# Stage one of an attention block: a chunk's last products issued behind the next chunk's transposes, and the next chunk's rows normalised ahead of v's evictions

## The chip, the cores and the metric

The kernel runs on one core of a Trainium2 chip. The metric is the device time of one execution in microseconds (us), as the median of several runs; lower is better. The engines are TensorE (PE in the profile, PEld its weight loads), VectorE (DVE), ScalarE (ACT) and GpSimd (POOL). SyncE (SP) issues most of the DMAs. Each engine works through its own instruction stream in the order written, and the streams meet at semaphores.

## What is computed

A layer norm without gain, an attention of 16 heads in which each query sees its 64 best keys by an index score and a window of 128, and a small feed-forward part of 64 units; all of it is added to x. Cut to what matters:

```python
xn = (x - mean(x)) / sqrt(var(x) + 1e-5)              # x: 4 x 2048 rows of 256
q, k, v = xn @ wq.T + bq, xn @ wk.T + bk, xn @ wv.T + bv
q_idx, k_idx = xn @ wqi.T + bqi, xn[:, :1920] @ wki.T + bki
top = top_k(relu(q_idx @ k_idx.T), 64)                # per query row
attn = softmax([q . k[top], q . k[1920:]] / 4) @ [v[top], v[1920:]] @ wo.T + bo
s = xn @ Win + bin                                    # 64 units
g = sum_h relu(s * W1[:, h] + b1[:, h]) * W2[:, h] + b2   # 16 inner units each
out = x + attn + g @ Wout + bout
```

## The kernel before

The program has two stages. **Stage one** (`phase_one`) takes the 8192 rows in 16 chunks of 512 (k = 0 to 15, each with four tiles of 128 rows) and writes q and k (each as three bf16 parts), v, the index projections and the residual with the feed-forward part (`residual`) to DRAM. **Stage two** (`phase_two`) does scores, softmax and values, with the top-64 selection of later rows beside it.

In a chunk of stage one the engines go through these steps:

- TensorE (`block_of` at L859): two transposed halves of the normalised rows (`xT0`, `xT1`, L864), s (L870), q and k in two halves each (L878), v in two halves (L887), the index projection (L894), sums of squares for a bound (`norms`, L903), g from the hidden units (L912), and last the product with Wout (`ffn0`, `ffn1`, L920). Each result goes to one of seven PSUM banks, in the order of the list `OUTS` (L394), round robin; `bank_free` waits until the result seven places earlier has been drained by ScalarE or VectorE.
- ScalarE (L637): copies xT to SBUF (L640), evicts s (L642), for each half of q and k evicts the first bf16 part and the squares (L653, L656, L658) and makes two of the eight pieces of the hidden units (L662). Then the square root for the next chunk's normalisation (`std`, L668), the index projection (L673) and g (`gT`, L677).
- VectorE (L763): for each half of q and k the rest behind the first part (L773); after q the moments of the next chunk's rows (`take_moments`: L725, L729, L732); v's halves with their bias (L785); between them the next chunk's rows normalised (`normalise`: L737, L740, which ends in `xn_ready`); the maximum of `norms` (L795, L798); last the product with Wout added into `res` (L804).
- GpSimd (L581): first x plus bias into `res` (L591, one instruction over all four tiles, once x has been loaded and the previous `res` has been stored), then the second and third bf16 part of each half of q and k (L598, L600).
- SP (L510): a chunk's early loads for stage two where there are some, then the load of x for the chunk after the next (L541, behind `res_ready` and `xn_ready`), the stores of q's and k's parts (L546, each behind its third part), of v (L550), of the index projection (L553) and of `res` (L555). `parts` is one buffer: ScalarE's first eviction of q in chunk k+1 waits for all four stores of chunk k (`parts_stored`, L651), and `res` is one buffer too.

Beside this, stage one already does pieces of stage two, in numbered slots, eight points to a chunk from chunk 2 on (`beside`, `drain_early`): window scores of the first query chunk (TensorE L271, VectorE L286) in slots 6 to 16 and 21 to 25, index scores (TensorE L320, drained by ScalarE L328) in slots 17 to 20, 27 to 30, 45 to 48, 62 to 65, 79 to 82 and 96 to 99, and the top-64 selection of four tiles on VectorE (L345 and L347 in turn, then L353), one operation in each slot from 21 to 96, that is from point 5 of chunk 4 to point 0 of chunk 14. They share one PSUM bank (`misc`), so each of them waits until the one before it has been drained. What SP loads early: the queries of the first chunk at k = 2 (L307), a query tile's index rows at k = 4, 5, 8, 10 and 13 (L227; at k = 5 the second pair waits for the index scores of slot 30, which is point 6 of chunk 5), the shift rows at k = 5 (L263), the keys of a head group at k = 6 and 8 (L248), its values at k = 7 and 9 (L256), and a transposed mask at k = 7, 9, 11 and 14 (L335). GpSimd loads the window keys at k = 2 (L311). The tile `keys` is also the scratch space of stage one, so x, the rests and the hidden units carry its name in the profile.

Of the kernel before, what the change touches and what calls it, by code (L numbers as in the profile page):

```python
# [384 lines left out]
def phase_one(nc, select, x_rows, wq, bq, wk, bk, wv, bv, wo, bo, wqi, bqi, wki, bki, Win, bin_, W1, b1, W2, b2,  # L385
# [16 lines left out]
    DVE_FREES = ["q0", "q1", "k0", "k1", "v0", "v1", "norms", "ffn0", "ffn1"]  # L402

    with ExitStack() as ctx:
# [80 lines left out]
        def filled(name, k):  # L485

            return k * len(OUTS) + NAMES.index(name) + 1

# [4 lines left out]
        def dve_count(name, k):  # L493
            return len(DVE_FREES) * (k + 1) + DVE_FREES.index(name) + 1

        @block.sync
        def _(sp):
# [11 lines left out]
            sp.dma_start(x_in[:, 1], x_rows[bass.ds(STAGE_ONE[1] * CHUNK, CHUNK)].rearrange("(t p) d -> p t d", p=P)).then_inc(x_loaded[1], 16)  # L509
            def block_of(k, m, u):  # L510
# [43 lines left out]
                sp.wait_ge(dve_freed, dve_count("ffn1", k))  # L554
                sp.dma_start(residual[rows_k].rearrange("(t p) d -> p t d", p=P), res[:, :, :])\  # L555
                    .then_inc(res_stored, 16)

            for k in range(CHUNKS):
                block_of(k, k // 2, k % 2)

# [8 lines left out]
        def _(pool):  # L569
# [11 lines left out]
            def block_of(k, m, u):  # L581
# [3 lines left out]
                if k == FIRST_SLOT:  # L585
# [98 lines left out]
        def _(dve):  # L684
# [78 lines left out]
            def block_of(k, m, u):  # L763
# [16 lines left out]
                for c in range(2):  # L780
# [9 lines left out]
                    if c == 0:  # L790
                        normalise(k + 1, 1 - u)
# [577 lines left out]
```

## Time and profile before

| | us |
|---|---|
| median of three runs | 3046.05 |
| lowest and highest run | 3039.10, 3046.14 |
| the profiled execution, device time | 3044.01 |
| the same, span of the profile | 3041.8 |
| stage one ends, and stage two starts, in the span at about | 454 |

Busy time over the whole span: TensorE 2924.4 us (96%), VectorE 2695.1 (89%), ScalarE 2348.6 (77%), GpSimd 323.9 (11%). The mean granted clock of TensorE is 0.994 of full speed. These shares are those of stage two above all, which fills 85% of the span; the change touches stage one alone, so stage one has to be read chunk by chunk. A matmul in fp32 is recorded as two instructions, and the end of a matmul is modelled.

### The profile page before, as it was taken

Reading aid. Unit: us, or ns where it says so; the run is one execution under the profiler, and the core shown is the slowest. Engines: PE = TensorE matmul, PEld = TensorE weight load, DVE = VectorE, ACT = ScalarE, POOL = GpSimd, SP = SyncE. Lnnn points to the kernel's source line nnn. Section 1 sums busy time; section 2 is a strip of 40 time slices with the busy share of each in tenths; the row PEclk is TensorE's granted clock in tenths of the full one; section 3 lists DMA queues with packets and bytes.
Section 4 is the critical chain, followed back from the end, with each engine's and each line's share of the span. In section 5 each row is a group of like instructions: output and inputs, shape, how many; then the busy total and the mean of one; then the engine's idle time right before and its main releaser. Section 6 shows DMA issues by size and latency. Waiting matters only on the chain.

```text
span 3041.8 us, 102307 instructions
## 1 busy us (share of the span) xinstructions
PE 2924.4 (96%) x47064; PEld 1080.2 (36%) x47064; DVE 2695.1 (89%) x2541; ACT 2348.6 (77%) x2607; POOL 323.9 (11%) x453
## 2 busy tenths in 40 slices
PE   6888988999999999999999999999999999999998
PEld 3444442333333333333333333333333333333332
DVE  4499967999999999999999999999999999999600
ACT  3545557888888888888888878888888888888886
POOL 3323333000000121000000220000002210000000
PEclk9999999999999999999999999999999999999999
DMA  3657446120212352211113440212123512021100
GB/s 111 159 144 179 138 150 89 16 52 17 52 29 47 73 89 39 42 24 38 38 36 63 73 84 18 45 18 52 29 56 66 90 38 46 18 42 26 23 16 9
DMA packets 284947, 180.38 MB, mean 59 GB/s; under 512 B 179315, under 2 KB 274326, under 8 KB 284502
## 3 DMA queue, kind: packets, MB, share of 16 engines
q1 hardware_dynamic: 268246, 139.97, 21.8%
q0 software_dynamic: 14368, 33.38, 5.8%
q8 instruction: 380, 6.23, 0.9%
q14 instruction: 65, 0.53, 0.1%
q10 hardware_dynamic: 1888, 0.28, 0.1%
HBM read 86.26 MB, written 55.05 MB: 46 GB/s over the span
## 4 chain that ended last, share of the span: by engine, by line
DVE 50%; PE 33%; issue 2%; ACT 0%; DVEq 0%; ACTq 0%
DVE index_scores L347 22%; DVE top L345 21%; PE scores L1309 12%; PE outs L1260 11%; PE scores L1217 4%; DVE maxima L286 4%; PE misc L1240 2%; DVE left_out L353 1%; PE scores L1204 1%; PE misc L1225 1%; PE misc L1231 1%; PE misc L271 0%; DVE normed L1113 0%; ACT probs L1096 0%; DVE shift_rest L295 0%
## 5 line engine op out<-in xcount | busy, mean ns | idle before, releaser
L1096 ACT ACTIVATE probs<-scores 128x1024 f32<-128x1024 f32 x2048 | 1980.5, 1024 | 404.2 <-PE scores L1309 402.4
L345 DVE MAX8 top<-index_scores 128x8 f32<-128x1920 f32 x512 | 1104.5, 2157 | 11.0 <-issue 0.7
L347 DVE MATCH_REPLACE8 index_scores<-top,index_scores 128x1920 f32<-128x1920 f32 x512 | 1097.0, 2143 | 0.0
L1309 PE MATMUL scores<-queries,keys 99*32 99x512 bf16 x16384 | 1074.0, 382 | 0.0
L1260 PE MATMUL outs<-probs,v_sb 128*17 128x512 f32 x8192 | 1063.1, 593 | 6.3 <-issue 4.7
L1309 PEld LDWEIGHTS scores<-queries,keys 99*32 99x32 bf16 x16384 | 350.5, 96 | 476.8 <-issue 252.6
L1217 PE MATMUL scores<-masks,exclude_diag 32*32 32x512 bf16 x15360 | 422.0, 386 | 9.8 <-issue 9.8
L1217 PEld LDWEIGHTS scores<-masks,exclude_diag 32*32 32x32 bf16 x15360 | 133.9, 88 | 557.7 <-ACT probs L1096 446.7
L1260 PEld LDWEIGHTS outs<-probs,v_sb 128*17 128x17 f32 x8192 | 216.3, 98 | 249.6 <-ACT probs L1096 31.9
L286 DVE TENSOR_REDUCE maxima<-misc 128x4 f32<-128x512 f32 x256 | 173.4, 677 | 34.7 <-PE misc L271 32.9
L271 PEld LDWEIGHTS misc<-window_keys,queries 96*32 96x32 bf16 (+1 forms) x3904 | 79.9, 95 | 199.1 <-issue 131.8
L1078 ACT ACTIVATE index_scores<-scores 128x960 f32<-128x960 f32 x116 | 112.6, 970 | 39.9 <-PE scores L1204 39.9
L1111 DVE RECIPROCAL inverse<-misc 128x16 f32<-128x16 f32 x64 | 15.7, 245 | 131.8 <-PE misc L1225 131.8
L271 PE MATMUL misc<-window_keys,queries 96*32 96x128 bf16 (+1 forms) x3904 | 102.3, 219 | 28.7 <-DVE maxima L286 23.2
L1204 PE MATMUL scores<-index_k,index_q 64*128 64x480 f32 x464 | 124.8, 615 | 0.0
L232 POOL DMA_DIRECT2D index_k<-index_qk x8 | 4.2, 527 | 1073.8 <-PE scores L1204 1065.7
L878 PE MATMUL bank<-xnT,wT 128*128 128x512 f32 x256 | 118.2, 605 | 0.0
L256 POOL DMA_DIRECT2D v_sb<-values x182 | 96.2, 537 | 140.2 <-DMA v_sb<-values 85.6
L248 POOL DMA_DIRECT2D keys<-k_parts x84 | 44.3, 529 | 534.0 <-DMA keys<-k_parts 275.8
L662 ACT ACTIVATE keys<-sT,b_c,w_c 128x512 f32<-128x512 f32 x128 | 97.4, 819 | 0.0
L353 DVE TENSOR_SCALAR left_out<-index_scores 128x1920 bf16<-128x1920 f32 x64 | 74.2, 1159 | 2.1
L600 POOL TENSOR_TENSOR parts<-keys,parts 128x512 bf16<-128x512 f32 x64 | 74.1, 1158 | 5.1
(104 smaller groups left out, 1329.1 us busy)
## 6 DMA issues: line engine op xcount, KB each, us to landing
queries<-q_parts SPq DMA_DIRECT2D x96, 256.0 KB, 4.2
keys<-k_parts POOLq DMA_DIRECT2D x84, 256.0 KB, 4.7
q_parts<-parts SPq DMA_DIRECT2D x32, 384.0 KB, 3.3
k_parts<-parts SPq DMA_DIRECT2D x32, 384.0 KB, 2.8
keys<-in_L_attn_x_dram SPq DMA_DIRECT2D x18, 512.0 KB, 3.9
values<-v_out SPq DMA_DIRECT2D x16, 544.0 KB, 5.1
residual<-res SPq DMA_DIRECT2D x16, 512.0 KB, 3.2
y<-residual SPq DMA_DIRECT2D x16, 512.0 KB, 4.6
```

Of the source, the lines that this page charges most:

```text
L271: mm = self.nc.tensor.matmul(self.misc[c:c + width, j * WINDOW:(j + 1) * WINDOW], queries[0:STACK, 4 * q + j, t * P + c:t * P + c + width] ...
L286: self.nc.vector.reduce_max(self.maxima[:, t, 4 * q:4 * q + 4], self.misc[:, :].rearrange("p (h w) -> p h w", h=4), mybir.AxisListType.X). ...
L345: self.nc.vector.max(self.top8[:, :], self.index_scores[p][:, :]).then_inc(self.topk_step, 1)
L347: self.nc.vector.match_replace(self.index_scores[p][:, :], self.top8[:, :], self.index_scores[p][:, :], -1.0)\
L353: self.nc.vector.tensor_scalar(self.left_out[:, :], self.index_scores[p][:, :], 0.0, None, mybir.AluOpType.is_ge)\
L878: mm = nc.tensor.matmul(out_bank(f"{name}{o}")[:, :], wT[:, i, c, o * P:(o + 1) * P], xnT[:, c], start=c == 0, stop=c == CC - 1)
L1078: nc.scalar.activation(select.index_scores[p][:, :].rearrange("p (a c) -> p a c", a=2)[:, :, i * PIECE:(i + 1) * PIECE], scores[:, buf * 2 ...
L1096: nc.scalar.activation(probs[s % 2][:, 2 * h:2 * h + 2], scores[:, buf * 2 * CHUNK:(buf + 1) * 2 * CHUNK] .rearrange("p (a s) -> p a s", a ...
L1204: mm = nc.tensor.matmul(score_bank(turn, half)[:, 0:PIECE], select.index_q[p][rows, :], select.index_k[rows, i * PIECE:(i + 1) * PIECE], s ...
L1217: nc.tensor.matmul(score_bank(turns_before(n, s) + j // 2, j % 2)[to, :], exclude_diag[at, at], masks[u][at, tile, :], start=True, stop=False)
L1260: mm = nc.tensor.matmul(outs[32 * j:32 * j + V_COLS, :], v_sb[:, q, j, kt * V_COLS:(kt + 1) * V_COLS], probs[s % 2][:, j], start=kt == 0, ...
L1309: mm = nc.tensor.matmul(score_bank(turn, j)[c * BLOCK:(c + 1) * BLOCK, :], keys[0:ROWS, head, at:at + BLOCK], queries[u][0:ROWS, head, :], ...
```

## The change

Three orders change, and with them the bookkeeping of counts and banks; no arithmetic is added or left out.

- On TensorE the product with Wout for chunk k (`fill_ffn`) is issued in chunk k+1, behind its transposes and ahead of its s; the last one follows the loop. `OUTS` has `ffn0` and `ffn1` behind `xT1`, so the seven banks are dealt out differently: the transposes now take the banks that k's halves left, and `ffn0` and `ffn1` those of v's halves.
- On VectorE the addition into `res` (`add_ffn`) moves to the head of chunk k+1, behind its point 0, and `normalise` moves from behind v's first half to right behind k's second half. ScalarE's square root moves from behind the last hidden unit to behind those of k's first half.
- Since `res` is finished later, SP stores it in chunk k+1 (`store_residual`), behind that chunk's early loads and mask. The load of x and GpSimd's x plus bias move behind the parts of q, ahead of those of k.

```diff
-    OUTS = [("xT0", "act"), ("xT1", "act"), ("s", "act"), ("q0", "dve"), ("q1", "dve"), ("k0", "dve"),
-            ("k1", "dve"), ("v0", "dve"), ("v1", "dve"), ("index", "act"), ("norms", "dve"), ("g", "act"),
-            ("ffn0", "dve"), ("ffn1", "dve")]
+    OUTS = [("xT0", "act"), ("xT1", "act"), ("ffn0", "dve"), ("ffn1", "dve"), ("s", "act"), ("q0", "dve"),
+            ("q1", "dve"), ("k0", "dve"), ("k1", "dve"), ("v0", "dve"), ("v1", "dve"), ("index", "act"),
+            ("norms", "dve"), ("g", "act")]
+    LATE = 2
...
+            def store_residual(k):
+
+                sp.wait_ge(dve_freed, dve_count("ffn1", k + 1))
+                rows_k = bass.ds(STAGE_ONE[k] * CHUNK, CHUNK)
+                sp.dma_start(residual[rows_k].rearrange("(t p) d -> p t d", p=P), res[:, :, :])\
+                    .then_inc(res_stored, 16)
...
                 if k in TURNS:
                     select.turn_mask(sp, TURNS.index(k), select.first_masks)
-                sp.wait_ge(res_ready, k + 1)
-                sp.wait_ge(xn_ready, k + 1)
-                after = STAGE_ONE[(k + 2) % CHUNKS]
-                sp.dma_start(x_in[:, u], x_rows[bass.ds(after * CHUNK, CHUNK)].rearrange("(t p) d -> p t d", p=P))\
-                    .then_inc(x_loaded[u], 16)
+                if k > 0:
+                    store_residual(k - 1)
                 for i, dst in enumerate((q_parts, k_parts)):
+                    if i == 1:
+                        sp.wait_ge(res_ready, k + 1)
+                        sp.wait_ge(xn_ready, k + 1)
+                        after = STAGE_ONE[(k + 2) % CHUNKS]
+                        sp.dma_start(x_in[:, u], x_rows[bass.ds(after * CHUNK, CHUNK)].rearrange("(t p) d -> p t d", p=P))\
+                            .then_inc(x_loaded[u], 16)
...
-                sp.wait_ge(dve_freed, dve_count("ffn1", k))
-                sp.dma_start(residual[rows_k].rearrange("(t p) d -> p t d", p=P), res[:, :, :])\
-                    .then_inc(res_stored, 16)
...
-                pool.wait_ge(x_loaded[u], 16 * (m + 1))
-                pool.wait_ge(res_stored, 16 * (k + 1))
-                nc.gpsimd.tensor_tensor(res[:, :, :], x_in[:, u],
-                                        bo_b[:, :].unsqueeze(1).to_broadcast([P, TILES, DIM]), ALU.add)\
-                    .then_inc(res_ready, 1)
                 for i in range(2):
+                    if i == 1:
+                        pool.wait_ge(x_loaded[u], 16 * (m + 1))
+                        pool.wait_ge(res_stored, 16 * (k + 1))
+                        nc.gpsimd.tensor_tensor(res[:, :, :], x_in[:, u],
+                                                bo_b[:, :].unsqueeze(1).to_broadcast([P, TILES, DIM]), ALU.add)\
+                            .then_inc(res_ready, 1)
...
+                        if i == 1 and c == 0:
+                            act.wait_ge(norm_step, 4 * (k + 1) + 3)
+                            nc.scalar.activation(std[:, :], var_eps[:, :], ACT.Sqrt).then_inc(std_ready, 1)
                         beside(k, 1 + 2 * i + c)
                 h.then_inc(hidden_ready, 1)
-
-                act.wait_ge(norm_step, 4 * (k + 1) + 3)
-                nc.scalar.activation(std[:, :], var_eps[:, :], ACT.Sqrt).then_inc(std_ready, 1)
...
             def block_of(k, m, u):
                 drain_early(k, 0)
                 beside(k, 0)
+                if k > 0:
+                    add_ffn(k)
...
                         take_moments(k + 1, 1 - u, m + u + 1)
+                    else:
+                        normalise(k + 1, 1 - u)
...
-                    if c == 0:
-                        normalise(k + 1, 1 - u)
                     beside(k, 5 + c)
...
                     tr.then_inc(pe_out, 1)
+                if k > 0:
+                    fill_ffn(k)
                 pe.wait_ge(act_freed, act_count("xT1", k))
                 bank_free("s", k)
```

`fill_ffn(k)` waits for `gT` of the chunk before and then holds the two groups of L920 as they were; `add_ffn(k)` holds the two additions of L804 as they were, with the wait on `res_ready` of the chunk before. `filled` and `dve_count` are shifted by two to match.

## Rows read from the trace of the kernel before

**Rows 1.** Windows by chunk: stretch, length, busy time (instructions) by engine, clock, DMA share, GB/s.
```profile
58.57:80.90 22.33, 20.80 (x77) 11.07 (x76) 10.37 (x24) 13.39 (x23) 12.92 (x15) 1.00 0.56 154
...
155.63:408.53 252.90, 225.64 (x784) 110.62 (x783) 244.37 (x343) 135.58 (x224) 85.32 (x82) 0.99 0.60 154
...
301.16:327.29 26.13, 23.41 (x81) 11.75 (x82) 25.95 (x37) 14.53 (x24) 9.40 (x9) 1.00 0.42 133
```
**Rows 2.** Timeline, chunk 0 to 1: start, length, engine, line, operation [idle before <-releaser].
```profile
48.50 3.65 PE L912 MATMUL bank<-keys,w_diag 128*64 128x512 f32 x16
52.94 2.00 PE L920 MATMUL bank<-wout,gT 128*128 128x256 f32 x8 [0.79 <-ACT gT L677]
54.77 1.04 PE L864 MATMUL bank<-ident,xn 128*128 128x128 f32 x8
56.55 0.70 PE L870 MATMUL bank<-xnT,win 128*128 128x512 f32 x1 [0.74 <-ACT xnT L640]
```
**Rows 3.** Timeline, chunk 2: the early loads, and the first matmuls that need them.
```profile
74.78 3.50 POOL L311 DMA_DIRECT2D window_keys<-k_parts  x6 [2.99 <-DMA k_parts<-parts]
...
78.02 0.36 SPq L555 DMA_DIRECT2D residual<-res  x1
78.42 3.94 SPq L307 DMA_DIRECT2D queries<-q_parts  x6
...
96.73 0.58 PE L271 MATMUL misc<-window_keys,queries 96*128 96x128 bf16 x4 [5.55 <-issue]
```
**Rows 4.** Waits, VectorE alone, 155.63 to 408.53: total, times, longest.
```profile
DVE keys L773 <- ACT squares L656: 3.5, 2, 1.9
DVE res L804 <- PE bank L920: 2.1, 2, 1.9
```
**Rows 5.** Timeline, chunk 5 and the start of chunk 6.
```profile
180.80 0.17 DVE L732 TENSOR_SCALAR var_eps<-mean_var 128x4 f32<-128x4 f32 x1
...
184.20 2.90 SPq L227 DMA_DIRECT2D index_q<-index_qk  x4
...
184.91 1.07 PE L320 MATMUL misc<-index_k,index_q 64*128 64x480 f32 x2
...
188.86 2.44 SPq L546 DMA_DIRECT2D k_parts<-parts  x2
...
195.27 2.15 DVE L345 MAX8 top<-index_scores 128x8 f32<-128x1920 f32 x1
...
199.99 0.69 ACT L653 ACTIVATE parts<-bank,bq_c 128x512 bf16<-128x512 f32 x1 [1.08 <-PE bank L878]
...
201.29 0.75 DVE L773 SCALAR_TENSOR_TENSOR keys<-bank,bq_c,parts 128x512 f32<-128x512 f32 x1 [1.61 <-ACT squares L656]
```
**Rows 6.** GpSimd's groups, 55 to 452: busy, mean ns | idle before <-releaser.
```profile
L600 POOL TENSOR_TENSOR parts<-keys,parts 128x512 bf16<-128x512 f32 x60 | 69.5, 1158 | 4.8
L598 POOL CAST parts<-keys 128x512 bf16<-128x512 f32 x60 | 36.5, 609 | 54.8 <-DVE keys L773 54.8
L591 POOL TENSOR_TENSOR res<-keys,bo_b 128x1024 f32<-128x1024 f32 x15 | 35.4, 2362 | 179.0 <-DMA residual<-res 179.0
```
**Rows 7.** The tile residual, 58 to 450: from issue to landing.
```profile
DMA to landing us min/median/max: 2.9/3.2/5.7
```
**Rows 8.** DMA issues in 200 to 210, while the keys load: KB each, median us to landing.
```profile
keys<-in_L_attn_x_dram SPq DMA_DIRECT2D x1, 512.0 KB, 10.6
```
**Rows 9.** Windows around the end of chunk 7's v, columns as in rows 1.
```profile
232.00:234.00 2.00, 0.98 (x5) 0.53 (x3) 1.93 (x10) 1.50 (x4) 0.00 (x0) 1.00 0.98 182
...
236.00:238.00 2.00, 2.00 (x3) 0.97 (x4) 2.00 (x3) 0.57 (x1) 1.06 (x2) 0.50 1.09 385
```
**Rows 10.** Timeline: normalising beside GpSimd's third part, and without it.
```profile
48.49 2.08 DVE L740 TENSOR_SCALAR xn<-keys,mean_var,rstd 128x256 f32<-128x256 f32 x4
...
187.19 1.38 DVE L740 TENSOR_SCALAR xn<-keys,mean_var,rstd 128x256 f32<-128x256 f32 x4
```
**Rows 11.** Timeline, chunk 13 to 14.
```profile
400.14 0.66 PE L864 MATMUL bank<-ident,xn 128*128 128x128 f32 x4 [2.00 <-DVE v_out L785]
```

More of the change, by code:

```diff
@@ L401, in phase_one @@
     ACT_FREES = ["xT0", "xT1", "s", "index", "g"]
-    DVE_FREES = ["q0", "q1", "k0", "k1", "v0", "v1", "norms", "ffn0", "ffn1"]
+    DVE_FREES = ["ffn0", "ffn1", "q0", "q1", "k0", "k1", "v0", "v1", "norms"]
     with ExitStack() as ctx:
@@ L485, in filled @@
         def filled(name, k):
-            return k * len(OUTS) + NAMES.index(name) + 1
+            at = k * len(OUTS) + NAMES.index(name)
+            skipped = 0 if at < LATE else LATE if k < CHUNKS else 2 * LATE
+            return at + 1 - skipped
         def act_count(name, k):
@@ L493, in dve_count @@
         def dve_count(name, k):
-            return len(DVE_FREES) * (k + 1) + DVE_FREES.index(name) + 1
+            return len(DVE_FREES) * (k + 1) + DVE_FREES.index(name) + 1 - LATE
         @block.sync
@@ L553, in block_of @@
                 sp.dma_start(index_qk[:, rows_k], i_out[:, :]).then_inc(i_stored, 16)
-                sp.wait_ge(dve_freed, dve_count("ffn1", k))
-                sp.dma_start(residual[rows_k].rearrange("(t p) d -> p t d", p=P), res[:, :, :])\
-                    .then_inc(res_stored, 16)
             for k in range(CHUNKS):
                 block_of(k, k // 2, k % 2)
+            store_residual(CHUNKS - 1)
             sp.wait_ge(parts_stored, 64 * (CHUNKS + 1))
@@ L761, in beside, with add_ffn @@
                     select.topk_op(dve, g, g % 2, r, (select.misc_drained, pro_job("index", g, 3) + 1))
+            def add_ffn(k):
+                for c in range(2):
+                    dve.wait_ge(pe_out, filled(f"ffn{c}", k))
+                    if c == 0:
+                        dve.wait_ge(res_ready, k)
+                    part = res[:, 2 * c:2 * c + 2]
+                    nc.vector.tensor_tensor(part, out_bank(f"ffn{c}")[:, :].rearrange("p (t d) -> p t d", t=2),
+                                            part, ALU.add).then_inc(dve_freed, 1)
             def block_of(k, m, u):
@@ L798, in block_of @@
                 nc.vector.tensor_tensor(norm_max[:, :], norm_max[:, :], norm_now[:, :], ALU.max).then_inc(max_kept, 1)
-                for c in range(2):
-                    dve.wait_ge(pe_out, filled(f"ffn{c}", k))
-                    if c == 0:
-                        dve.wait_ge(res_ready, k + 1)
-                    part = res[:, 2 * c:2 * c + 2]
-                    nc.vector.tensor_tensor(part, out_bank(f"ffn{c}")[:, :].rearrange("p (t d) -> p t d", t=2),
-                                            part, ALU.add).then_inc(dve_freed, 1)
                 beside(k, 7)
@@ L809, in _ @@
                 block_of(k, k // 2, k % 2)
+            add_ffn(CHUNKS)
             dve.wait_ge(setup_pe, 2)
@@ L857, in beside, with fill_ffn @@
                         select.turn_maxima(select.misc_filled)
+            def fill_ffn(k):
+                pe.wait_ge(act_freed, act_count("g", k - 1))
+                for o in range(2):
+                    bank_free(f"ffn{o}", k)
+                    for j in range(2):
+                        t = 2 * o + j
+                        mm = nc.tensor.matmul(out_bank(f"ffn{o}")[:, j * DIM:(j + 1) * DIM],
+                                              gT[:, t * P:(t + 1) * P], wout[:, :], start=True, stop=True)
+                    mm.then_inc(pe_out, 1)
             def block_of(k, m, u):
@@ L882, in block_of @@
                 for o in range(2):
-                    bank_free(f"v{o}", k)
+                    if k > 0:
+                        bank_free(f"v{o}", k)
                     for j in range(2):
@@ L914, in block_of @@
                 mm.then_inc(pe_out, 1)
-                pe.wait_ge(act_freed, act_count("g", k))
-                for o in range(2):
-                    bank_free(f"ffn{o}", k)
-                    for j in range(2):
-                        t = 2 * o + j
-                        mm = nc.tensor.matmul(out_bank(f"ffn{o}")[:, j * DIM:(j + 1) * DIM],
-                                              gT[:, t * P:(t + 1) * P], wout[:, :], start=True, stop=True)
-                    mm.then_inc(pe_out, 1)
             for k in range(CHUNKS):
                 block_of(k, k // 2, k % 2)
+            fill_ffn(CHUNKS)
             pe.wait_ge(max_kept, CHUNKS)
```

## Prediction, made before the changed kernel was run

> **What bounds the kernel now.** I read the windows by chunk first, because the shares of the whole page are those of stage two. Stage one has two regimes [rows 1]. In chunk 1 the period is 22.33 us and VectorE is busy for only 10.37 of it: TensorE sets the pace, and its 20.80 us are modelled ends without its short stalls. In chunk 10 the period is 26.13 us and VectorE is busy for 25.95: there VectorE does eight top-64 operations beside its own work and sets the pace. This second regime runs from 155.63 to 408.53, with 244.37 of 252.90 us busy. So the change can gain a full TensorE stall at boundaries outside that stretch, and inside it only what VectorE idles; its listed waits are 3.5 + 2.1 us and single ones up to 1.9 [rows 4].
>
> Next I read the timeline at a boundary [rows 2]. From the end of g's matmuls (48.50 + 3.65 = 52.15) to the first matmul of s (56.55) pass 4.40 us, in which TensorE waits 0.79 for gT and 0.74 for the copies of xT.
>
> I give positions in the time of the trace before, and call "lead" how much earlier the changed kernel gets there.
>
> **One boundary.** With the transposes (1.04) while ScalarE makes gT, and the product with Wout (2.00) while it copies xT, both waits have cover. Where nothing is waited for, the groups overlap by 0.17 (52.94 + 2.00 against 54.77), so each hidden wait returns its 0.75 and some 0.2 more: 1.9 us per boundary, at least 1.5 [rows 2]. If the cover were gone the two waits would be back, no more. VectorE's addition and GpSimd's work here have slack of several us.
>
> **Chunks 0 to 2.** Two boundaries are worth 3.8 us to TensorE, but it then runs into a load: it waits 5.55 us for the queries and window keys of the first chunk, until 96.73 [rows 3]. So the lead behind this point is that of the load. The load is issued by GpSimd at 74.78, when chunk 1's parts have landed, and by SP at 78.42, behind the residual store at 78.02. In the changed kernel SP no longer waits for that residual, so the queries go out as soon as the parts have landed. These come 1.9 us earlier by the boundary and about 1 later because GpSimd now puts its 2.36 us of x plus bias between q's and k's parts, part of which fills a gap [rows 6]. That gives 73.9 against 78.42, a lead of 4.5 at the issue. The engines of the DMA are full from about 76 us on, so the transfer does not simply shift: I take a lead of 3.3 (from 1.0, the lead of the window keys alone, to 4.5). TensorE gets there 3.8 earlier and waits as long as before or longer, so its clock should fall as it does now. The residual of chunk 1 lands behind the queries; GpSimd's k parts of chunk 2 follow it, with some 3 to 4 us to spare.
>
> **Boundaries 2 to 3 and 3 to 4:** 1.9 each, 3.8 together. The lead at the start of the top-64 stretch is 3.3 + 3.8 = 7.1 us.
>
> **Chunk 5: the moved store meets a wait.** SP stores the residual of chunk 4 now behind the early loads of chunk 5. These are twelve shift rows and then the index rows at 184.20, of which the last pair waits for slot 30's matmuls (184.91 + 1.07) [rows 5]. Before, the store was long done, and all of q's and k's stores went out by 191.3. Now a chain hangs on this wait: residual store, its landing (3.2, between 2.9 and 5.7 [rows 7]), x plus bias (2.36), two times two instructions of k's parts (2 x 1.8 = 3.6 [rows 6]), k's last store and its landing (taken as 3.2), then ScalarE's eviction and square of chunk 6's q (1.3, from 199.99 to VectorE's 201.29). Slot 30 itself comes later relative to VectorE: ScalarE's square root stands ahead of k's second half and of the drains of slots 27 and 28, and its input var_eps is ready only at 180.97 [rows 5]. I put the end of slot 30 at 187.3, an estimate between 185 (no effect, VectorE's small lead) and 188.5. Then: 187.3 + 1.4 for the issue of the pair = 188.7, + 3.2 + 2.4 + 3.6 + 3.2 + 1.3 = 202.4. VectorE takes the rest of q at 201.29 before, after 1.61 of idling. So this place costs 1.1 us against before, where without the chain VectorE would have gained its idle time. TensorE now stands still for 3 us or more between index scores of chunk 5, and may fall to its lower level; I add 0.9. Together -2.0 (from +3, no chain and no idling, to -5).
>
> **Chunks 6 to 9.** In chunks 6 and 8 the residual store stands behind six key loads. A load issued right behind them took 10.6 us to land [rows 8]. By the same chain k's parts of chunk 6 land about 1.6 us before VectorE is through with its top-64 operations, those of chunk 8 some 5 us before. Chunks 7 and 9 (values, then the mask) have more room. Cost taken: 0, to -4. In chunk 7 the square root again holds back a drain of index scores (slot 45), so TensorE idles some 4 us at the end of v; before it had 0.98 of 2.00 us busy in 232 to 234, and a granted clock of 0.50 in 236 to 238 [rows 9], that is the lower level of 1.2 GHz. The idle time of 1.9 [rows 4] that VectorE has at the start of chunk 8 stays, I take it: 0, between +1.9 and -2.
>
> **Normalising beside GpSimd.** The four operations take 2.08 us beside GpSimd's third part and 1.38 without [rows 10]. In the top-64 stretch GpSimd was idle when they ran; now they come right behind k's second half, and GpSimd has been made later. Mostly one top-64 operation (2.15 [rows 5]) still stands between. I take one collision in all: -0.7, bounds 0 and 9 x 0.7 = 6.3.
>
> The Trainium skill, "SBUF — State Buffer", section "SBUF: two separate sides", has a rule that speaks against this change: GpSimd and a VectorE operation in a two-port mode hold a shared port pair in turn, and "the other fully blocks" for a whole instruction. By it the sum would be that of the third rival below; the 0.7 us above are of the kind it describes.
>
> **Chunk 13 to 14 and 14 to 15.** Before, the second transpose waits 2.00 for v's drain [rows 11]; now the second product with Wout does, and the copy of xT no longer follows it: +0.5. The boundary 14 to 15 is outside the top-64 stretch: +1.9. The last chunk has no transposes behind it: 0.
>
> **Sum:** 3.3 + 3.8 - 2.0 + 0 - 0.7 + 0.5 + 1.9 = 6.8, about 7 us. Stage two starts earlier by that and is the same. Against the profiled execution's 3044.0 that is 3037.0; the median of the runs shown is 2.0 above that execution, so **3039.0** on the scale of the median.
>
> **Rivals.**
>
> 1. *The chain through the residual store does not bite.* For it: GpSimd waits 179 us for that store now and is only 11% busy, so much of the chain may be slack. Then VectorE's 5.6 us of waiting [rows 4] mostly goes: 3.3 + 3.8 + 5.6 + 0.5 + 1.9 = 15, 3031. Against it: the sum above misses VectorE's time of before by 1.1 us in chunk 5 even with quick landings. Chance 0.20.
> 2. *The loads of chunk 2 eat the first boundaries.* If the queue of transfers is what ends at 96.73, the lead there is 1.0: a gain of 4.5, 3041.5. For it: the DMA engines are full; against it: the residual's 512 KB are out of the way. Chance 0.12.
> 3. *Normalising collides in every chunk of the stretch.* At 0.7 in nine chunks the gain is 6.8 + 0.7 - 6.3 = 1.2, 3045; if VectorE stood still for a whole x plus bias (2.36) in each, the loss would be 21 and the time 3060. For it: the 2.08 [rows 10]; against it: GpSimd is through with k's last part in 1.8 us, less than the top-64 operation ahead. Chance 0.10.
> 4. *Slower:* the residual store behind the early loads makes `parts` the bound at q of chunks 6 to 9. Price: landing 10.6 instead of 3.2 is 7.4 us, in chunks 6 and 8, and some 8 us of value issues plus the mask in chunks 7 and 9. It decides from the point where k's last store lands after VectorE's point 0 and the addition of the next chunk. Missing by 4.5 us in each of four chunks costs 18: 3046 + 11 = 3057. Against it: the margins above. Chance 0.08.
> 5. *That the boundary keeps its stall* would need gT or xT to be later than the work put in front; the rows exclude more than a tenth of a us each.
>
> **How the numbers follow.** The forecast has chance 0.50, with its own range 3034 to 3044. The range for 8 in 10 runs from 3031 (rival 1) to 3047 (rival 3's first price, and the forecast with the bad ends of chunk 5 and of chunks 6 to 9). About 0.3%, some 9 us, can be told from no change. Faster by more than that, under 3037: rival 1 and about a quarter of the forecast, 0.34. Slower by more: rival 4 and the far end of rival 3, 0.08. Within: 0.58.
>
> **What would show each step.** The timeline at a boundary should have transposes, product with Wout and s without a wait, g's end to s in 2.5 us. The first window scores should start near 93.4 (96.73 - 3.3), with a wait of 5 to 6 us. At k = 5 the residual store should be issued near 181.6 in the new trace (188.7 - 7.1), and VectorE should wait 3 us or more for q's squares in chunk 6. `xn` at 1.38 in the stretch speaks against rival 3, and no wait for squares in chunks 7 to 10 against rival 4. Stage one should end near 447. Waits of VectorE in the stretch under 2 us in all would prove the forecast wrong, as would a lead that shrinks by more than 5 us between 155 and 408.

## Result and the profile after

| | before | changed |
|---|---|---|
| median, us (20 runs each) | 3041.53 (3038.64 to 3046.14) | 3047.31 (3044.74 to 3051.18) |
| ratio, 95% interval | | 1.0018, 1.0012 to 1.0024 |
| profiled execution, us / span | 3044.01 / 3041.8 | 3051.18 / 3049.0 |
| stage two begins (first memset of `outs`) | 454.27 | 459.60 |

The change costs 5.5 us, where a gain of 7 was forecast. In the traces stage one ends 5.3 us later, although its first eviction of s comes 2.80 us earlier (32.21 against 35.01). The stage-two lengths of all traces below lie between 2584.6 and 2589.4 us (2587.5 before, 2589.4 changed), with no pattern by edit, so I read stage one alone. A trace is one execution: that of the changed kernel is the slowest of its twenty, 3.9 us above their median, and that of the kernel before 2.5 above its own. So the traces tell where time goes, and the ratios what it comes to.

The windows by chunk of the changed kernel, chunks 1 to 7, each from one eviction of s (ScalarE's sT) to the next. The columns are those of [rows 1]: length, busy time of TensorE, its weight loads, VectorE, ScalarE and GpSimd, then clock, DMA share and GB/s.

```profile
52.66:73.11 20.45, 20.45 (x77) 11.05 (x76) 11.40 (x24) 13.28 (x23) 12.52 (x15) 1.00 0.56 168
73.11:104.57 31.46, 23.88 (x88) 12.17 (x87) 10.05 (x24) 13.27 (x22) 9.60 (x10) 0.84 0.92 173
104.57:132.80 28.23, 24.73 (x112) 12.78 (x110) 16.34 (x32) 13.28 (x23) 10.39 (x11) 0.94 0.48 145
132.80:161.15 28.35, 26.96 (x104) 12.53 (x102) 19.42 (x32) 15.22 (x27) 9.30 (x9) 1.00 0.39 122
161.15:195.79 34.64, 29.83 (x95) 13.96 (x93) 31.93 (x46) 15.56 (x27) 9.15 (x9) 0.90 0.19 61
195.79:223.46 27.67, 22.54 (x77) 11.57 (x76) 21.56 (x32) 13.29 (x22) 10.43 (x10) 0.94 0.89 191
223.46:253.67 30.21, 25.65 (x83) 12.07 (x83) 30.04 (x37) 14.99 (x26) 9.37 (x9) 0.94 0.74 190
```

The same view of the kernel before, chunks 3 to 7:

```profile
112.06:138.14 26.08, 23.28 (x112) 12.53 (x110) 15.01 (x32) 13.39 (x23) 10.42 (x11) 1.00 0.48 147
138.14:168.82 30.68, 27.20 (x104) 12.61 (x102) 18.50 (x32) 15.43 (x26) 9.39 (x9) 1.00 0.39 121
168.82:198.23 29.41, 26.86 (x95) 12.49 (x93) 28.91 (x44) 15.46 (x27) 9.42 (x9) 1.00 0.38 104
198.23:221.50 23.27, 21.02 (x77) 11.05 (x76) 21.52 (x33) 13.49 (x22) 9.34 (x9) 1.00 1.02 208
221.50:250.60 29.10, 25.92 (x83) 12.01 (x82) 28.65 (x40) 15.10 (x25) 9.37 (x9) 0.94 0.63 176
```

Chunk 1 is 1.9 us shorter than in [rows 1], with TensorE busy all through. Chunks 3 and 4 together are the same (56.58 against 56.76): 3 lost 2.2 and 4 won 2.3. Chunk 5 lost 5.2 and chunk 6 4.4; these two are where the lead went. In both the granted clock fell against the kernel before (0.90 and 0.94 against 1.00), as it did in chunk 3 (0.94 against 1.00).

**The boundary** is as meant. Timeline of the changed kernel, chunk 0 to 1 (start, length, engine, line), against [rows 2]: transposes, product with Wout and s follow one another without a wait, from g's end at 48.12 to s at 50.74.

```profile
47.52 0.60 PE L945 MATMUL bank<-keys,w_diag 128*64 128x512 f32 x2
48.05 1.09 PE L894 MATMUL bank<-ident,xn 128*128 128x128 f32 x8
48.98 1.92 PE L885 MATMUL bank<-wout,gT 128*128 128x256 f32 x8
50.74 1.88 PE L902 MATMUL bank<-xnT,win 128*128 128x512 f32 x4
```

**Chunk 2**, against [rows 3]: the loads leave at 69.93 and 70.28, and the first window scores start at 90.97, 5.8 us earlier. Of this 4.1 is not the change. The first eviction of s is 2.80 earlier, from work ahead of the loop that the change does not touch, and in chunk 0 the products of q and k take 7.03 us in place of 8.31, a further 1.28; the traces of e3 and e12, in which the product with Wout stands where it stood before, also have a chunk 0 of 22.4 and 22.3 us and not 23.6. What is left is 1.7 us. From chunk 1's eviction of s to the window scores pass 38.3 us, where 38.2 passed before: at this load the lead is that of the one boundary ahead of it.

```profile
69.93 2.40 POOL L311 DMA_DIRECT2D window_keys<-k_parts  x4 [3.02 <-DMA k_parts<-parts]
70.28 1.97 SPq L307 DMA_DIRECT2D queries<-q_parts  x2
...
90.97 0.58 PE L271 MATMUL misc<-window_keys,queries 96*128 96x128 bf16 x4 [7.58 <-issue]
```

**Chunk 3.** The four normalising operations take 3.19 us, where 1.38 is their time without company [rows 10]. They run beside GpSimd's parts of k, which its sum of x and bias has pushed back, and VectorE's maximum and with it TensorE wait behind them (`...` stands for lines left out):

```profile
113.08 2.36 POOL L605 TENSOR_TENSOR res<-keys,bo_b 128x1024 f32<-128x1024 f32 x1
...
116.07 1.16 POOL L613 TENSOR_TENSOR parts<-keys,parts 128x512 bf16<-128x512 f32 x1
116.37 3.19 DVE L753 TENSOR_SCALAR xn<-keys,mean_var,rstd 128x256 f32<-128x256 f32 x4
...
119.47 0.68 DVE L286 TENSOR_REDUCE maxima<-misc 128x4 f32<-128x512 f32 x1
...
120.21 0.40 PE L271 MATMUL misc<-window_keys,queries 96*128 96x128 bf16 x4 [2.22 <-DVE maxima L286]
```

**Chunk 5 and the start of 6**, against [rows 5]:

```profile
174.33 0.17 DVE L745 TENSOR_SCALAR var_eps<-mean_var 128x4 f32<-128x4 f32 x1
...
174.53 0.20 ACT L679 ACTIVATE std<-var_eps 128x4 f32<-128x4 f32 x1 [3.53 <-DVE var_eps L745]
...
175.25 1.96 PE L320 MATMUL misc<-index_k,index_q 64*128 64x480 f32 x2 [3.00 <-ACT index_scores L328]
...
184.35 1.07 PE L320 MATMUL misc<-index_k,index_q 64*128 64x480 f32 x2
...
186.58 0.59 SPq L518 DMA_DIRECT2D residual<-res  x1
...
190.02 2.37 POOL L605 TENSOR_TENSOR res<-keys,bo_b 128x1024 f32<-128x1024 f32 x1 [17.66 <-DMA residual<-res]
...
194.20 2.15 SPq L560 DMA_DIRECT2D k_parts<-parts  x2
...
200.46 0.69 ACT L666 ACTIVATE parts<-bank,bq_c 128x512 bf16<-128x512 f32 x1 [3.99 <-DMA k_parts<-parts]
201.76 0.75 DVE L798 SCALAR_TENSOR_TENSOR keys<-bank,bq_c,parts 128x512 f32<-128x512 f32 x1 [7.00 <-ACT squares L669]
```

Two chains can be read here. ScalarE stands 3.53 us before the square root, because VectorE has the variance ready only behind a top-64 operation (MATCH_REPLACE8, 170.43 to 172.57) and the moments; the drain of an index piece is queued behind it, TensorE waits 3.00 for that drain, and its next pieces run at 1.96 us where the same two take 1.07. Then the residual store, behind the wait for slot 30 (184.35), GpSimd's sum, k's parts, and VectorE's 7.00 us of waiting for q's squares. Not all of the 7.00 is this chain's: in e6 below, where the store leaves early and ScalarE has no wait for k's parts, VectorE still waits 4.09 there, for TensorE, which chunk 5 has made late:

```profile
199.58 0.75 DVE L800 SCALAR_TENSOR_TENSOR keys<-bank,bq_c,parts 128x512 f32<-128x512 f32 x1 [4.09 <-ACT squares L671]
```

### The profile page after: what moved, and what is told of

Its sections match the earlier page's. It is cut to its first block, busy times and chain, and to the rows that moved or that the text cites. A ratio compares the mean times of both kernels' runs of the same rounds, so it can differ in the third digit from the quotient of the medians.

```text
span 3049.0 us, 102307 instructions
## 1 busy us (share of the span) xinstructions
PE 2927.8 (96%) x47064; PEld 1081.2 (35%) x47064; DVE 2707.4 (89%) x2541; ACT 2347.0 (77%) x2607; POOL 324.9 (11%) x453
## 4 chain that ended last, share of the span: by engine, by line
DVE 50%; PE 33%; issue 2%; ACT 0%; DVEq 0%; ACTq 0%
DVE index_scores L347 22%; DVE top L345 21%; PE scores L1335 12%; PE outs L1286 11%; PE scores L1243 4%; DVE maxima L286 4%; PE misc L1266 2%; DVE left_out L353 1%; PE scores L1230 1%; PE misc L1251 1%; PE misc L1257 1%; PE misc L271 0%; DVE normed L1139 0%; ACT probs L1122 0%; DVE shift_rest L295 0%
```

## Experiments

Each was measured beside the kernel before; the ratio is the one to rely on, since the median of before moved between 3042.99 and 3044.75 from one set of runs to the next. "Chunk 5" and the like are periods from one eviction of s to the next. The expectations weigh three theories: the collision (normalising beside GpSimd), the square root (ScalarE waits for the variance) and the residual store (it stands behind SyncE's early loads).

| run | median us | ratio, 95% interval |
|---|---|---|
| e1 late products alone | 3045.94 | 1.0001, 0.9991 to 1.0012 |
| e2 e1 + square root early | 3048.47 | 1.0009, 0.9997 to 1.0020 |
| e3 root and normalisation moved, alone | 3053.21 | 1.0026, 1.0016 to 1.0036 |
| e4 changed, store ahead of loads from chunk 3 | 3052.45 | 1.0024, 1.0014 to 1.0034 |
| e5 e1 + store first from chunk 5 | 3034.80 | 0.9968, 0.9955 to 0.9980 |
| e6 changed + store first from chunk 5 | 3045.31 | 1.0003, 0.9994 to 1.0013 |
| e7 e5, sum of x and bias behind k's parts | 3051.00 | 1.0025, 1.0013 to 1.0036 |
| e8 changed, short GpSimd | 3035.51 | 0.9966, 0.9954 to 0.9978 |
| e9 e5 + square root early | 3043.72 | 0.9999, 0.9991 to 1.0008 |
| e10 e6, square root behind the drain | 3043.95 | 0.9998, 0.9990 to 1.0007 |
| e11 e6, square root behind k's second half | 3040.11 | 0.9984, 0.9975 to 0.9994 |
| e12 before, sum and load of x between q and k | 3047.67 | 1.0016, 1.0005 to 1.0026 |

**e1, e2, e3: the two halves of the change.** e1 takes back the square root (first half of the cut) and the normalisation (second half); e2 takes back the normalisation alone; e3 is the kernel before with both moved as in the changed kernel and nothing else:

```diff
-                        if i == 1 and c == 0:
-                            act.wait_ge(norm_step, 4 * (k + 1) + 3)
-                            nc.scalar.activation(std[:, :], var_eps[:, :], ACT.Sqrt).then_inc(std_ready, 1)
...
+                act.wait_ge(norm_step, 4 * (k + 1) + 3)
+                nc.scalar.activation(std[:, :], var_eps[:, :], ACT.Sqrt).then_inc(std_ready, 1)
...
-                    else:
-                        normalise(k + 1, 1 - u)
...
+                    if c == 0:
+                        normalise(k + 1, 1 - u)
```

> Of the change, only the late products are kept (with the additions to the residual tile, its store and the sum of x and bias where they stand in the changed kernel); the square root goes back behind hidden and the normalisation back behind the first eviction of v. Collision theory (the normalisation right behind k runs beside GpSimd's copies and subtractions, and each takes longer): the trace loses the operations of normalising above 1.5 us, chunk 3 keeps its lead, and the time is 3036 to 3040 us, below the kernel before (3041.5). Square-root theory (ScalarE waits for the variance ahead of k's second half, TensorE idles behind it): the same time, since both are undone, but the waits of 3.5 and 2.4 us ahead of the square root go while the normalisation was not the matter; the next run tells the two apart. Residual-store theory (the store stands behind SyncE's early loads, the sum of x and bias and with it k's parts come late): it is still there, so the time stays at 3045 to 3048 and the wait of 7 us for q's squares in chunk 6 stays.

> As the changed kernel, but the normalisation alone goes back behind the first eviction of v; the square root stays behind k's first half on ScalarE. Collision theory: the same as the run with both undone, within 1 us, 3036 to 3040 us. Square-root theory: the gain is not there, 3044 to 3047 us, and ScalarE's wait of 3.5 us ahead of chunk 5's square root stays with the 3 us of TensorE behind it. Residual-store theory: 3045 to 3048 here and in the run with both undone.

> The other half alone: the kernel before, with its square root moved behind k's first half and its normalisation right behind k; last products, residual store and sum of x and bias where they were. Collision theory: in this kernel GpSimd's sum of x and bias stands ahead of q's parts and not between q's and k's, so it is further from the normalisation; the parts of k still collide, one to three chunks pay 1 to 2 us, and TensorE may start its transposes sooner, 3041 to 3045 us. Square-root theory: 3044 to 3048 us, with ScalarE's wait ahead of the square root in chunks 5, 7 and 9. Residual-store theory: no change against the kernel before, 3041 to 3042 us.

No theory held alone. In total e1 lies where the residual-store theory had it, and e1 and e2 are not told apart (1.0001 and 1.0009, with intervals that overlap); the chunks show all three. Chunk 5 takes 29.41 us before and 28.58 in e1, but 34.40 in e2 and 35.01 in e3: wherever the square root is early, 5.6 to 5.8 us more. Chunk 3 takes 24.49 in e1 and e2, but 28.23 in the changed kernel and 27.87 in e3 (26.08 before): wherever the normalisation is right behind k. And e1 still loses 8.4 us in chunk 6 (31.71 against 23.27): GpSimd waits 11.6 and 8.7 us for the residual store, ScalarE 5.02 for k's parts. e3 is slower than any theory had it; it has the costs and none of the gain.

**e4, e5, e6: the residual store ahead of SyncE's early loads.**

```diff
+                if k > BESIDE:
+                    store_residual(k - 1)
                 if k == BESIDE:
                     sp.wait_ge(i_stored, 16 * (BESIDE + 1))
...
-                if k > 0:
+                if 0 < k <= BESIDE:
                     store_residual(k - 1)
```

BESIDE is 4. e4 has FIRST_SLOT, which is 2, in both places, so that the early store starts at chunk 3; e5 also has the edit of e1.

> As the changed kernel, but from chunk 3 on SyncE stores the last chunk's residual tile at the head of its chunk, ahead of the early loads and their waits. Residual-store theory: the store of chunk 5 leaves near 179 us in place of 186.6, GpSimd's wait of 17.7 us shrinks under 10, the wait of 7 us for q's squares in chunk 6 goes, and so does the collision of left_out with the late sum; 3040 to 3043 us. Collision and square-root theories: these waits go too, but the lead is lost elsewhere, above all in chunks 3, 5 and 7, which do not depend on the store; 3044 to 3047 us.

> The run with the late products alone, and SyncE's store of the last residual tile put at the head of its chunk from chunk 5 on (chunk 4's loads of the index queries keep their place ahead of it). Residual-store theory, for chunks 6 to 10: in the run with the late products alone these took 31.7, 25.2, 29.3, 24.3 and 27.0 us, 8.4 more than before, with GpSimd's waits of 11.6 and 8.7 us for the store and a wait of 5.0 us of ScalarE for k's parts. With the store early these waits go, most of the 8 us comes back, and the time is 3036 to 3040 us. If what costs there is the order of the sum of x and bias on GpSimd, not the store, under 2 us come back: 3043 to 3046.

> The changed kernel with the same early store from chunk 5 on. The store ahead of chunk 4's loads cost 7 us in the run before this one (period of chunk 4 35.1 against 28.4), and chunks 5 and 6 together took 57.8 in place of 62.3. Residual-store theory: chunk 4 is back at 28.4, the 4.5 us of chunks 5 and 6 stay, 3041 to 3044 us. Square-root theory: chunk 5 still takes 34 to 35 us against 29.4 before, so it stays at least 4 us above the run with late products and early store.

e4 missed: it gained nothing on the changed kernel (1.0024 and 1.0018, with intervals that overlap). In chunk 4 the store, which waits for VectorE's additions, now stood ahead of the loads of the index queries. Timeline of e4, TensorE at the first index pieces; the chunk took 35.1 us in place of 28.4:

```profile
140.05 1.94 PE L320 MATMUL misc<-index_k,index_q 64*128 64x480 f32 x2 [4.16 <-issue]
```

With the store first only from chunk 5 on, chunk 6 takes 23.00 us in e6 (27.67 in the changed kernel) and chunks 6 to 8 76.9 in e5 (86.2 in e1). In ratio the store is worth 0.0033 or 10 us between e1 and e5, 0.0015 or 4.6 us between the changed kernel and e6; e6 lies just above its expected range. e5 beats both kernels and its own expectation: 10 us (0.32%) below before, 15 below the changed one. Chunk 5 of e6 kept its 34.6, as the square-root theory had it.

**e9: the square root alone, on e5.**

```diff
+                        if i == 1 and c == 0:
+                            act.wait_ge(norm_step, 4 * (k + 1) + 3)
+                            nc.scalar.activation(std[:, :], var_eps[:, :], ACT.Sqrt).then_inc(std_ready, 1)
                         beside(k, 1 + 2 * i + c)
```

> The run that beats both kernels (late products, early store from chunk 5, normalisation behind v, square root behind hidden: 3034.8 us), with the square root alone back behind k's first half on ScalarE. Square-root theory: ScalarE waits 3.5 us for the variance in chunk 5, TensorE's next index piece waits for its drain, the clock falls, and chunk 5 takes 34 to 35 us in place of 28.6; chunk 7 takes 30 to 31 in place of 25.0 unless the lower speed before it gives some back; in all 3040 to 3045 us. Collision theory: the normalisation does not stand behind k, so the time stays within 1.5 us of 3034.8.

Windows of chunks 5, 6, 7, first e5, then e9:

```profile
161.89:190.47 28.58, 26.57 (x95) 12.47 (x93) 28.11 (x42) 15.58 (x26) 9.40 (x9) 1.00 0.37 109
190.47:215.68 25.21, 22.17 (x77) 12.32 (x76) 25.04 (x37) 13.52 (x22) 9.41 (x9) 0.93 1.01 193
215.68:240.66 24.98, 23.92 (x83) 11.50 (x82) 24.81 (x37) 14.91 (x26) 9.41 (x9) 1.00 0.80 195
```

```profile
159.24:193.97 34.73, 29.73 (x95) 13.97 (x93) 32.01 (x46) 15.58 (x26) 9.38 (x9) 0.90 0.30 89
193.97:217.00 23.03, 20.64 (x77) 11.07 (x77) 19.81 (x32) 13.41 (x22) 9.41 (x9) 1.00 1.03 226
217.00:248.09 31.09, 26.32 (x83) 12.24 (x82) 30.89 (x39) 15.02 (x25) 9.38 (x9) 0.89 0.64 157
```

One instruction moved: 6.2 us more in chunk 5, 2.2 less in 6, 6.1 more in 7, together 10.1, and 0.0031 (9.4 us) in the ratio. This is the square-root theory's price where the store is early. It and the store's price overlap and can't be added: with the store late the same root costs 0.0008, 2.4 us (e1 to e2), and with the root early the store is worth 4.6 us and not 10.

**e10, e11: where the root could stand.** In e10 it changes places with `beside(k, 1 + 2 * i + c)`; in e11 its condition is `i == 1 and c == 1` and it stands ahead of the last pair of hidden. Both keep the normalisation right behind k.

> The changed kernel with the early store from chunk 5 (3045.3 us), and on ScalarE the square root behind the drain of the index piece that stands there, not ahead of it; one instruction and its wait change places with another. Square-root theory, if TensorE's wait for the drain and the clock are what costs: chunk 5 falls from 34.6 to 29 to 31 us, chunk 7 from 31.1 to 26 to 28, in all 3037 to 3040 us. If the cost is that ScalarE takes up k's second half late: nothing changes, 3045.

> As the run before this one, but the square root stands behind both evictions of k's second half, ahead of the last two hidden operations; the normalisation stays right behind k on VectorE. Square-root theory: the variance has long been there when ScalarE comes to it, so ScalarE waits under 0.5 us for it in every chunk, the index drain is not held, and chunks 5 and 7 take 28 to 30 and 25 to 27 us; 3036 to 3039 us. VectorE meets the root 0.2 us behind k's second squares, at no price. Collision theory: what stays above 3034.8 us is the normalisation beside GpSimd's sum and parts, 1 to 2 us in chunks 3 and 4.

e10 missed for the square-root theory: chunk 5 took 36.1 us, chunk 7 31.9. Its second line held: ScalarE still stands 3.26 us and takes up k's second half late, and the next drain is behind that. So holding the one drain that stood behind the root was not the cost by itself: ScalarE stands as long, and TensorE waits 2.74 us for its next drain:

```profile
175.10 0.21 ACT L682 ACTIVATE std<-var_eps 128x4 f32<-128x4 f32 x1 [3.26 <-DVE var_eps L747]
...
178.28 1.66 PE L320 MATMUL misc<-index_k,index_q 64*128 64x480 f32 x2 [2.74 <-ACT index_scores L328]
```

e11 went a part of the way (31.7 and 30.3): the variance was not "long there", ScalarE still waited for it, as the timeline of e11 shows in chunks 5 and 7:

```profile
178.67 0.20 ACT L677 ACTIVATE std<-var_eps 128x4 f32<-128x4 f32 x1 [1.27 <-DVE var_eps L747]
...
232.94 0.20 ACT L677 ACTIVATE std<-var_eps 128x4 f32<-128x4 f32 x1 [2.56 <-DVE var_eps L747]
```

**e8: GpSimd's instructions shortened.**

```diff
+                        n_d = DIM if k == 0 else 16
-                        nc.gpsimd.tensor_tensor(res[:, :, :], x_in[:, u],
+                        nc.gpsimd.tensor_tensor(res[:, :, 0:n_d], x_in[:, u, :, 0:n_d],
...
+                        n_s = CHUNK if k == 0 else 64
-                        nc.gpsimd.tensor_copy(parts[:, i, c, 1], rest[:, i, c])
+                        nc.gpsimd.tensor_copy(parts[:, i, c, 1, 0:n_s], rest[:, i, c, 0:n_s])
...
```

> The changed kernel, in which GpSimd's sum of x and bias writes 16 of 256 columns, and its copies and subtractions of q and k 64 of 512, in every chunk but the first; this leaves out most of the second and third part of q and k and of the residual. The same instructions, waits and stores stay. Collision theory: every normalising operation takes 0.35 us, a chunk's 1.38, and left_out 1.15 in all four cases; with the shorter GpSimd the parts also leave earlier. The 6.6 us of longer VectorE work in the stretch go and the time is 3037 to 3041 us. Square-root theory: chunk 5 keeps 33 to 35 us with ScalarE's wait of 3.5 us, since no work of GpSimd is ahead of it, and the gain stays under 5 us: 3042 to 3046.

The view of the tile xn on VectorE, 105 to 300 (min/median/max ns), of the changed kernel and then of e8:

```profile
L753 DVE TENSOR_SCALAR xn<-keys,mean_var,rstd x28: 400/413/1316, 116.4 to 299.4; 128x256 f32<-128x256 f32 x28
```

```profile
L755 DVE TENSOR_SCALAR xn<-keys,mean_var,rstd x28: 407/410/414, 116.0 to 288.3; 128x256 f32<-128x256 f32 x28
```

The collision is shown: with short GpSimd instructions none of the 28 is long. Chunks 3 and 4 take 24.79 and 27.88 us, 4.1 less than before, and chunk 6 22.81, as its k's parts come early whatever the store does. Chunks 5 and 7 keep 34.3 and 30.9, and ScalarE's wait is there: the square root is a cost of its own. Both theories' lines held where each spoke of its own chunk, but the total, 3035.51, is below both of their ranges. It is no version: it leaves work out, and shorter GpSimd instructions also bring k's parts forward, so its gain is not the price of the collision alone.

**e7 and e12: the place of the sum.** Both move blocks whole: in e7 the sum and the load of x go behind k's parts, in e12 (on the kernel before) they go between q's and k's.

> Late products, early store, and GpSimd's sum of x and bias behind k's parts in place of between q's and k's; the load of the x after next goes behind the store of k's parts. If k's parts come late because the sum stands ahead of them: ScalarE's waits for the stored parts go in every chunk, 1 to 3 us below the run with the sum between. If it is the load of x that then comes late: VectorE waits for x at the moments, 1 to 2 us in a chunk, and the time is 3045 us or more. Collision theory: the sum then runs beside VectorE's eviction of v and the maximum, which write or read PSUM, and the normalisation keeps 1.38 us more often.

> The kernel before, with only the places of GpSimd's sum of x and bias and of the load of the x after next changed: between q's and k's parts, where the changed kernel has them; products, additions, residual store, square root and normalisation stay. The question is what carried the run at 3034.8 us, 8 us below the kernel before. If it is the late products (each boundary 1.9 us shorter where TensorE has the lead): the chunks 0 and 1 keep 23.6 and 22.3 us here, and the time is 3042 us or more, since q's parts leave sooner by up to 2.4 us but k's as late as before. If it is the new place of the sum: chunks 6 to 8 fall from 77.9 to 76.9 us as they did there, and the time is 3037 to 3040 us.

In e7 the sum fell upon the normalisation behind v0: in each of the 14 chunks between 50 and 440 one operation of the four takes 1.1 to 2.4 us. Its view of xn, 50 to 440, and TensorE's waits there:

```profile
L752 DVE TENSOR_SCALAR xn<-keys,mean_var,rstd x56: 400/404/2448, 66.6 to 429.4; 128x256 f32<-128x256 f32 x56
...
PE bank L893 <- DVE xn L752: 24.0, 9, 4.9
```

In e5 these waits sum to 17.2 us. The time, 3045 us or more, was as expected if the load of x came late, but for another reason: no wait for x at the moments appeared. The collision theory had put the sum beside v's eviction and was wrong on the place. e12 is 0.16% slower than before, takes 22.33 us in chunk 0 (23.56 before) and 22.33 in chunk 1, where the late products give 20.45, and takes 80.3 in 6 to 8 (77.9 before): the sum's new place costs, and e5's gain comes from the late products, with the sum paid for.

## Why the prediction was wrong, by its own steps

- **One boundary, 1.9 us: right.** 22.33 to 20.45 in chunk 1, 27.59 to 25.71 in chunk 14.
- **Lead of 3.3 behind chunk 2's loads: mis-sized, 1.7.** The 5.76 of the trace looks like more, but 2.80 of it is the start and 1.28 the slower first products of the trace before; this is luck of the two executions and not the change. The step was right in its kind: the load sets the lead, and 1.7 lies within its bounds of 1.0 and 4.5. The wait was 7.6, not 5 to 6.
- **Boundaries 2 to 3 and 3 to 4, 3.8: failed, 0.0.** The lead is 5.76 at the window scores and 5.79 at the first top-64 operation (149.84 against 155.63). The first boundary did come, since the lead is 7.49 at the next eviction of s (104.57 against 112.06), and was lost again. TensorE's time was counted and nothing asked of what next ends a wait. In chunk 3 the normalisation takes the gain; this is that chunk in e6 and then in e9, which differ in the place of the normalisation alone:

```profile
105.26:133.55 28.29, 24.79 (x112) 12.94 (x110) 16.38 (x32) 13.28 (x22) 10.40 (x11) 0.94 0.48 143
```

```profile
104.10:128.59 24.49, 22.98 (x112) 12.52 (x110) 15.38 (x32) 13.30 (x23) 10.36 (x11) 1.00 0.51 147
```

  In chunk 4 there is a second load: with the lead kept, e5's first index piece waits for keys that were issued at 128.26:

```profile
133.60 1.04 PE L320 MATMUL misc<-index_k,index_q 64*128 64x480 f32 x2 [2.00 <-DMA index_k<-index_qk]
```

- **Chunk 5, -2.0: the step that failed most; mechanism half seen, size off.** Chunks 5 and 6 cost 9.6. I added 0.9 for TensorE's standing still and its clock; e1 to e2, before to e3 and e5 to e9 put the early square root at 5.6 to 6.2 in that chunk alone. The end of slot 30 was an estimate without links, 187.3, or 180.2 in the new trace; it came at 185.42 there. The residual store went at 186.58, not 181.6. The chain behind it took 15.2 us to VectorE's q (201.76), where 13.7 was added up: k's last store took 4.5 from the end of the parts to ScalarE's eviction, not 3.2, and the other links were within 0.3. With the store early e6 gives back 4.7 in chunk 6. VectorE's wait for q's squares was 7.0 (3 or more was forecast), 4.1 of it without the chain.
- **Chunks 6 to 9, 0 and 0: failed.** The bounds were -4 for the store and -2 to +1.9 for chunk 7. Chunk 6 belongs to the step above; 7 to 9 lost 2.9 (82.56 against 79.66). TensorE's idling in chunk 7 was seen rightly (4.56 us ahead of an index piece), but the square root did more there than cost nothing: in e9 it costs 6.1, in the changed kernel 1.1 more than before, since the store's chain had already made VectorE late.
- **Normalising, -0.7, one collision: mis-sized, and put down to the wrong move.** In the stretch of the top-64 operations the normalising took 4.7 us more than before (17.2 against 12.5), left_out 2.0 more, in chunks 6 to 9 only. But e6, with the normalisation behind k and the store early, has 12.4 there, and e1, with the normalisation behind v and the store late, 18.5: in this stretch it is the late sum that collides, and the late store that makes it late. The move itself collides in chunks 3 and 4. There e6 against e9 are 28.29 and 24.49 us in chunk 3, a cost of 3.8, and 28.36 and 30.66 in chunk 4, since with the lead gone TensorE does not meet the load there. Of the 3.8, 1.0 is the longer normalising (3.19 against 2.22 us); TensorE waits behind it and its granted clock is 0.94 in place of 1.00, and no run splits the rest. In all the two runs, 1.0003 and 0.9999, are not told apart.
- **13 to 14, +0.5: failed in sign**, -0.4 (25.27 against 24.91). **14 to 15, +1.9: right.**
- **Rivals.** Number 1 did not come. Number 2, a lead of 1.0 at the loads of chunk 2, was nearer than the trace seems to say (1.7). Number 3 was right on the single instruction (blocked by a whole one) and wrong on how often: three chunks of nine in the stretch. Number 4 took place at q of chunks 6 and 7, where ScalarE waited 3.99 and 2.17 for k's parts, and not at 8 and 9. The test named last, a lead that shrinks by more than 5 us between 155 and 408, came out: 10.8 us, from +5.8 to -5.0 (the last top-64 work ends at 413.58 against 408.53).
- **Level.** The forecast stood on a median of three runs, 3046.05; twenty gave 3041.53.

One edit after another, in ratios: e5 0.9968; square root early 0.9999 (e9); normalisation behind k 1.0003 (e6); store behind the loads 1.0018 (the changed kernel). The price of each depends on what is there already, so these are steps of one path and not shares. What stays open is the price of the normalisation alone, not told apart from nothing, how the store's and the root's prices overlap, and whether e5 with an index load that is issued earlier would keep the 2.0 us of chunk 4; that was not tried.

## What to carry to other kernels

When an instruction with a wait moves forward on an in-order engine, price the wait at its new place by when the engine that releases it gets there, in the chunk where that engine is slowest, and then everything queued behind it. A lead is worth only what the next load lets through: list every load that the faster engine will meet before adding up boundaries. A fix of a queue's order needs its own look at what it now stands ahead of: the same store was worth 10 us (e1 to e5) placed first from chunk 5 on, and cost 7 in chunk 4. And two changes that make the same engine late do not add up: price each with the other there and without it.

## What the runs showed of the hardware

VectorE's normalising and left_out operations wait for a whole GpSimd instruction, and not in proportion to the overlap. In chunk 6 of the changed kernel the sum ends at 218.91, and left_out, which takes 1.16 us elsewhere, ends 1.01 after that:

```profile
216.54 2.37 POOL L605 TENSOR_TENSOR res<-keys,bo_b 128x1024 f32<-128x1024 f32 x1 [9.39 <-DMA residual<-res]
216.80 3.12 DVE L353 TENSOR_SCALAR left_out<-index_scores 128x1920 bf16<-128x1920 f32 x1
```

Single xn operations took up to 2.45 us in e7 and 2.49 in e1, 0.40 being their own. Not every VectorE operation is hit: the MATCH_REPLACE8 that runs beside the sum of 190.02 to 192.39 keeps its 2.14 us.

```profile
190.78 2.14 DVE L347 MATCH_REPLACE8 index_scores<-top,index_scores 128x1920 f32<-128x1920 f32 x1
```

The rule of the Trainium skill, "SBUF — State Buffer", section "SBUF: two separate sides", is that GpSimd and a VectorE operation in a two-port mode exclude each other for whole instructions. The block of left_out agrees with it; no run here shows in which mode an operation ran. A blocked VectorE operation cost more than the 0.7 us that [rows 10] had shown.

TensorE's granted clock fell to 0.50 (1.2 GHz) behind its 3.00 us of standing still in chunk 5. Windows of the changed kernel, the clock in the third column from the end:

```profile
172.00:175.00 3.00, 0.25 (x1) 0.00 (x0) 2.93 (x11) 0.47 (x2) 0.35 (x1) 1.00 0.04 7
175.00:177.00 2.00, 1.75 (x2) 0.50 (x2) 2.00 (x2) 2.00 (x5) 0.00 (x0) 0.55 0.04 8
177.00:179.00 2.00, 2.00 (x5) 1.51 (x5) 2.00 (x4) 1.12 (x2) 0.00 (x0) 0.50 0.04 6
```

The same index pieces took 1.96 us in place of 1.07; the chunk's TensorE time rose by 3.0 us (26.86 to 29.83). In this chunk the gap of 3.00 us was so followed by as much again of longer matmuls.
